# Reordering the first projections and the head stacks of a four-layer graph network

### What is the reference?

```python
def layer(x, f): return x + f(relu(layernorm(x)))
# layer 0: 4 heads of 32; softmax of clipped scores, masked where adj == 0
q, k, v = (h @ W.T + b for W, b in (Wq, Wk, Wv)); s = clip(q @ k.T / sqrt(32), -10, 10)
out = softmax(where(mask == 0, -10, s)) @ v @ Wo.T + bo + h; out = layernorm(out) * gamma + beta
# layer 1: one graph attention head (leaky relu of e_src + e_dst), elu
# layer 2: 4 heads of 32; softmax(where(adj == 0, -inf, q @ k.T / sqrt(32))) @ v @ wo.T + bo
# layer 3: graph attention with 8 heads of 16 and a prior made from adj, W_out
```

### What does the change do?

Layer 0: the loads of `adjT` and of `rows` are issued only once both halves of x have landed. DVE takes the block statistics of half 1 before it applies the norm to half 0, and makes mask 0 between the queries of half 0 and of half 1. PE transposes half 1 right behind the projections of half 0 and projects the values half by half; its wait for `weights_in` moves behind layer 0, and `prepare_weights` moves in DVE's loop from chunk 0 to chunk 3. Layer 2: PE projects half 1's keys and queries ahead of half 0's heads 2 and 3; half 1's stacks use slots 2 and 0 only, the first scores (slot 1) come after its first two heads, and the bias of the values is added after the second row maximum.

```diff
-PREPARE_AT = 1
+PREPARE_AT = 3
-            return slot[(2 + 2 * h + of_q) % 3][:, i * HALF:(i + 1) * HALF]
+            s = 2 * h + of_q
+            if i == 0:
+                return slot[(2 + s) % 3][:, 0:HALF]
+            home, b = slot[0 if of_q else 2], 0 if s & 2 else 1
+            return home[:, b * HALF:(b + 1) * HALF]
...
                 sp.dma_start(xin[:, cs], a["x"][:, cs]).then_inc(S[f"x_in{i}"], 16)
+            sp.wait_ge(S["x_in1"], 16)
...
-                    if s >= 3:
-                        pe.wait_ge(S["q_stacked" if (s - 3) % 2 else "k_stacked"], stacked(i, (s - 3) // 2))
+                    if i == 0 and s >= 3:
+                        pe.wait_ge(S["q_stacked" if (s - 3) % 2 else "k_stacked"], stacked(0, (s - 3) // 2))
+                    if i == 1 and h >= 1:
+                        pe.wait_ge(S["q_stacked" if of_q else "k_stacked"], stacked(1, h - 2) if h >= 2 else H0)
...
+            def first_projections():
+                values = acc[:].rearrange("p i c -> p (i c)")
+                h_transposed(0, 0, slot[2])
+                pe.wait_ge(S["weights0_in"], 2 * 16)
                 for i in range(NH):
+                    project_T(0, slot[0], wT[:, WK, :], i).then_inc(S["k_psum"], 1)
+                    project_T(0, slot[1], wT[:, WQ, :], i).then_inc(S["q_psum"], 1)
+                    if i == 0:
+                        h_transposed(0, 1, slot[2])
+                    last = project_rows(values, hT, wT[:, WV, :], i)
+                last.then_inc(S["v_psum"], 1)
+            def queries_keys():
+                h_transposed(2, 0, slot[2])
+                project_T(2, slot[0], wT[:, 4 + WK, :], 0).then_inc(S["k_psum"], 1)
+                project_T(2, slot[1], wT[:, 4 + WQ, :], 0).then_inc(S["q_psum"], 1)
+                keep_clock(slot[2][:, HALF:HALF + P], WARM)
+                stack_heads(0, range(0, 1))
+                h_transposed(2, 1, slot[2])
+                stack_heads(0, range(1, 2))
+                project_T(2, slot[0], wT[:, 4 + WK, :], 1).then_inc(S["k_psum"], 1)
+                project_T(2, slot[1], wT[:, 4 + WQ, :], 1).then_inc(S["q_psum"], 1)
+                stack_heads(0, range(2, H0))
+                project_values(1)
...
+                    if w < H0:
+                        pe.wait_ge(S["k_stacked"], stacked(1, h))
+                    if w == 0:
+                        pe.wait_ge(S["q_stacked"], H0)
+                    if w == 1:
+                        pe.wait_ge(S["q_stacked"], stacked(1, H0 - 1))
...
-                pe.wait_ge(S["k_stacked"], stacked(1, H0 - 1))
-                pe.wait_ge(S["q_stacked"], stacked(1, H0 - 1))
+                stack_heads(1, range(0, 2))
                 scores(0)
+                stack_heads(1, range(2, H0))
                 scores(1)
...
-            queries_keys(0)
+            first_projections()
+            layer0()
             pe.wait_ge(S["weights_in"], n_weights)
-            layer0()
             layer1()
-            queries_keys(1)
+            queries_keys()
...
-                stacked_keys(0, range(EARLY_HEADS, H0))
+                stacked_keys(0, range(1, 2))
                 upper_parts(1)
+                stacked_keys(0, range(2, H0))
...
+            act.wait_ge(S["x_in1"], 16)
             act.dma_start(rows[:].rearrange("p r c -> p (r c)"),
...
+                    if n == PREPARE_AT:
                         prepare_weights()
                         softplus_start()
...
                 for w in range(UNITS2):
+                    if w < 2:
+                        stacked_queries(1, range(2 * w, 2 * w + 2))
                     row_max(w)
+                    if w == 1:
+                        values(1)
...
+            norm_stats(0, xin)
+            v.wait_ge(S["x_in1"], 16)
+            block_stats(1, xin)
+            norm_apply(0, hx, xin).then_inc(S["h_ready"], 1)
+            half_stats(1)
+            norm_apply(1, hx, xin).then_inc(S["h_ready"], 1)
+            queries0(0)
             layer0_mask(0)
+            queries0(1)
             values(0)
...
-            stacked_queries(0)
+            stacked_queries(0, range(0, 2))
             lower_parts(1)
-            stacked_queries(1)
-            values(1)
+            stacked_queries(0, range(2, H0))
             layer2()
```

More of the change, by code:

```diff
@@ L52 @@
 UNITS2 = T * H0
-EARLY_HEADS = 1
 WARM = 4
@@ L460, in stack_heads @@
                     mm(dst, flat[:, 0:P], parts[:, 1, cs], start=False, stop=True).then_inc(S["stack_psum"], 1)
-            def queries_keys(k):
+            def first_projections():
+                values = acc[:].rearrange("p i c -> p (i c)")
+                h_transposed(0, 0, slot[2])
+                pe.wait_ge(S["weights0_in"], 2 * 16)
                 for i in range(NH):
[L465 to L477, removed]
+                    project_T(0, slot[0], wT[:, WK, :], i).then_inc(S["k_psum"], 1)
[16 more added lines that the diff above has]
+                project_values(1)
             def layer0():
@@ L622, in layer2 @@
                         scores(w + 2)
+                    if w == T_LAG:
+                        pe.wait_ge(S["k_stacked"], stacked(1, H0 - 1))
                     if w >= T_LAG:
@@ L878, in layer1 @@
                 inverse_deviation(1)
-                stacked_keys(0, range(EARLY_HEADS))
+                stacked_keys(0, range(0, 1))
                 h_transposed(2, [1], at=2)
-                stacked_keys(0, range(EARLY_HEADS, H0))
+                stacked_keys(0, range(1, 2))
                 upper_parts(1)
+                stacked_keys(0, range(2, H0))
             def layer2():
@@ L972, in _ @@
                 inverse_deviation(i)
-            act.wait_ge(S["weights0_in"], 2 * 16)
+                h_transposed(0, [i], at=2)
+                if i == 0:
+                    act.wait_ge(S["weights0_in"], 2 * 16)
             for i in range(NH):
-                h_transposed(0, [i], at=2)
                 keys0(i)
@@ L1000, in half_blocks, with block_stats, norm_stats, half_stats @@
                 return range(T) if i is None else range(i * T // 2, (i + 1) * T // 2)
-            def norm_stats(i, src):
-                ts = half_blocks(i)
-                for t in ts:
+            def block_stats(i, src):
+                for t in half_blocks(i):
                     last = v.bn_stats(bnst[:, t, :], src[:, t * P:(t + 1) * P])
                 link(last)
+            def norm_stats(i, src):
+                block_stats(i, src)
+                half_stats(i)
+            def half_stats(i):
+                ts = half_blocks(i)
                 for t in ts:
@@ L1371, in layer3 @@
                     v.tensor_tensor(xs[:, cs], xs[:, cs], slot[0][:, cs], ALU.add).then_inc(S["x_done"], 1)
[L1374 to L1380, removed]
+            v.wait_ge(S["x_in0"], 16)
+            norm_stats(0, xin)
[5 more added lines that the diff above has]
+            queries0(0)
             layer0_mask(0)
+            queries0(1)
             values(0)
```

### Where does the old version spend its time?

How to read it: one execution, slowest core, us unless ns; L and a number is a source line. 1 busy time by engine, 2 the same in 40 slices (tenths; PEclk the granted TensorE clock), 3 DMA queues, 4 the chain that set the end, 5 groups by cost and what they waited for, 6 DMA issues and landing times.

```text
span 325.9 us, 5213 instructions; the slowest of 8 cores (321.9 to 325.9 us)
## 1 busy us (share of the span) xinstructions
PE 270.4 (83%) x2001; PEld 146.1 (45%) x2009; DVE 246.7 (76%) x470; ACT 209.8 (64%) x302; POOL 145.5 (45%) x76
## 2 busy tenths in 40 slices
PE   4585998889776577978889999999999878978665
PEld 4251222113115347956657777777755312322214
DVE  1539697778996839785799888887676899999043
ACT  2213779998752379544489888888232799999602
POOL 4081355673446000007999990000000279999900
PEclk9769999999997857997999999999999979998779
DMA  7993000000001000001430000000000000000001
GB/s 154 268 329 126 2 0 3 0 0 2 0 2 50 17 0 0 2 1 56 139 130 2 2 0 2 2 3 2 2 1 0 0 0 2 0 3 0 0 2 64
DMA packets 3913, 11.15 MB, mean 34 GB/s; under 512 B 688, under 2 KB 944, under 8 KB 3888
## 3 DMA queue, kind: packets, MB, share of 16 engines
q1 hardware_dynamic: 3456, 9.90, 9.9%
q10 hardware_dynamic: 432, 0.92, 1.1%
HBM read 10.29 MB, written 0.52 MB: 33 GB/s over the span
## 4 chain that ended last, share of the span: by engine, by line
PE 50%; DVE 23%; ACT 13%; issue 8%; POOL 4%; DMA 2%; SPq 0%; DVEq 0%; ACTq 0%
PE psum L414 11%; PE psum L589 6%; PE acc L609 5%; PE psum L430 5%; POOL tiles L400 4%; ACT tiles L947 4%; DVE ring L1118 3%; ACT tiles L948 3%; PE psum L577 3%; PE acc L724 3%; PE acc L517 2%; PE acc L577 2%; DMA xin<-in_x 2%; DVE bnst L1006 2%; ACT ring L816 2%
## 5 line engine op out<-in xcount | busy, mean ns | idle before, releaser
L400 POOL TENSOR_TENSOR tiles<-tiles,edge 128x1024 f32<-128x1024 f32 x21 | 49.3, 2386 | 65.4 <-ACT tiles L948 65.4
L381 POOL TENSOR_SCALAR maskB<-v 128x1024 bf16<-128x1024 int32 x8 | 28.9, 3632 | 45.2 <-DVE hn L1031 44.8
L816 ACT ACTIVATE ring<-psum 128x1024 f32<-128x1024 f32 x32 | 32.0, 1019 | 16.3 <-PE psum L501 16.3
L724 PE MATMUL acc<-tiles,v 128*32 128x512 f32 x132 | 36.0, 690 | 4.0 <-POOL tiles L400 4.0
L1255 DVE CUSTOM_DVE_ANT_0 ring<-psum,maskB 128x1024 f32<-128x1024 f32 x32 | 38.7, 1215 | 0.0
L888 ACT ACTIVATE ring<-ring,small 128x1024 f32<-128x1024 f32 x32 | 36.5, 1142 | 2.9 <-DVE small L1255 2.9
L373 POOL TENSOR_TENSOR xs<-xs,tC 128x512 f32<-128x512 f32 x13 | 20.5, 1574 | 32.6 <-DVE tC L1128 32.5
L414 PE MATMUL psum<-ident,ring 128*128 128x128 f32 x256 | 33.4, 273 | 0.0
L414 PEld LDWEIGHTS psum<-ident,ring 128*128 128x128 f32 x256 | 29.4, 141 | 5.7 <-issue 1.8
L1357 DVE SCALAR_TENSOR_TENSOR ring<-psum,vn,edge 128x1024 f32<-128x1024 f32 x24 | 29.2, 1276 | 2.3 <-PE psum L683 1.9
L724 PE MATMUL acc<-ring,v 128*32 128x512 f32 x96 | 28.3, 755 | 2.9 <-DVE ring L1357 2.7
(11 more groups left out here) (245 smaller groups left out, 658.6 us busy)
## 6 DMA issues: line engine op xcount, KB each, us to landing
edge<-in_adjT SPq DMA_DIRECT2D x8, 512.0 KB, 13.6
v<-in_adj SPq DMA_DIRECT2D x8, 512.0 KB, 3.4
rows<-in_rows ACTq DMA_DIRECT2D x1, 640.0 KB, 12.6
xin<-in_x SPq DMA_DIRECT2D x2, 256.0 KB, 5.4
out<-xs SPq DMA_DIRECT2D x2, 256.0 KB, 2.2
wT<-in_matrices SPq DMA_DIRECT2D x1, 320.0 KB, 14.1
wT<-in_matrices ACTq DMA_DIRECT2D x1, 256.0 KB, 4.2
w<-in_L_gnn_W SPq DMA_DIRECT2D x2, 64.0 KB, 13.3
```

The source lines that it names most:

```text
L400: pool.tensor_tensor(tile, tile, edge[:, n % T, :], ALU.mult).then_inc(S["p3_pool"], 1)
L724: last = mm(sums3[32 * h:32 * h + 32, i * HALF:(i + 1) * HALF], v3[:, c, 4 * g + h, :], tile3(n, h)[:, i * HALF:(i + 1) * HALF], start=Fal ...
L816: go(ring[:, u % RING, :], slot[slot0(u)], ACT.Exp, scale=SCALE).then_inc(S["e0_done"], 1)
```

### What were the times without the change?

| what | value |
|---|---|
| median of 3 runs | 328.7 us (326.92 to 329.34) |
| the profiled execution | 327.73 us, span 325.9 us on its slowest core |
| PE busy | 270.4 us (83%) |
| DVE busy | 246.7 us (76%) |
| ACT busy | 209.8 us (64%) |
| GpSimd (POOL) busy | 145.5 us (45%) |
| the chain that ended last | PE 50%, DVE 23%, ACT 13%, issue 8%, POOL 4%, DMA 2% |

### What happened to the run time?

The kernel now needs 0.75% less time.

The change takes 325.85 us (median of 14 runs) against 328.14 us before, a ratio of 0.9925 with an interval of 0.9899 to 0.9951: 2.5 us or 0.75% faster. The forecast was 324.0 us, from terms that add up to 4.5 us.

The account below looks back on a forecast made before the run. The prediction took the starts of layers 0 and 2 to lie on the chain, so their gains should reach the end. Its terms gave 328.7 - 4.0 - 0.5 = 324.2; it predicted 324.0 us, range 321.0 to 327.3.

Parts of the forecast that it names:

- Layer 0's net: Layer 0: first clip 5.5 us sooner, minus 1.5 us for preparing the weights in the loop; net 4 us gained.
- Layer 0's start: Before layer 0's loop: no wait for weights, x sooner, mask 0 earlier; DVE's first clip at about 25 instead of 30.5.
- near 22: PE's first scores in layer 0 near 22 instead of 27.3, since projections, 3.78 us for two, still set the pace.
- Preparing the weights in the loop: Layer 0's loop: about 2.4 us of DVE work moves in, where DVE is close to full; 1.5 us lost.
- That a start's gain reaches the end: Starts of layers 0 and 2: both lie on the chain, so what a start gains or loses should reach the end.
- Layer 2, forecast 0.5 us gained: Layer 2's start: first scores about 3 us sooner, but only 0.5 us gained.
- The reason against a larger gain: Layer 2: four query copies and the value addition still precede the third row maximum on DVE; PE has the same work.
- The strongest way to slower: Delayed adjT loads make masks late, or half clock into layer 0's loop, and layer 2's second scores held up; about 331 us.

### Why was the prediction right, and where its sum was off?

**The main cause.** The kernel is faster because nothing ahead of layer 0's loop waits any longer for weights that layer 0 doesn't use. With TensorE's wait for them put back alone, the changed kernel took 333.5 us instead of 325.9, more than the 328.1 before: that wait is worth more than the whole gain. It needs VectorE's edits beside it. Before, VectorE prepared some of those same weights right ahead of its first clip (the step that it does on each exponentiated score tile of layer 0), and the chain of waits ran through VectorE (start us, us, what):

```profile
26.72 1.20 DVE maskB L1046 x2
27.93 0.20 DVE pair L1082
...
30.28 0.08 DVE beta L1098
...
30.49 0.69 DVE ring L1118
```

An estimate from these rows: with TensorE's wait alone moved, the first clip would still have come near 30.4. That was not tried. With layer 0's edits alone, and layer 2 in its old order, the ratio to before was 0.987 in each of two measurements, 4.2 to 4.3 us.

**Layer 0's net, forecast 4.0 us gained.** The mechanism was right. That the size came out so near is partly luck: the start gained more than forecast and the loop lost more, and the two misses offset each other.

**Layer 0's start, forecast 5.5 us.** The first clip on VectorE came at 24.02 instead of 30.49 on the slowest core, which is 6.5 us, and 7.0 us earlier on the average of eight cores; the first scores came at 19.49, where "near 22" had been forecast. The forecast had taken 3.78 us for two projections at the lower clock; on this core the second pair took 1.88 us, at the upper one. Of TensorE's gain of 7.8 us VectorE kept back a part: masks 1 and 2 took 3.46 us instead of 1.20, with GpSimd's bias adds (2.36 and 2.81 us) now beside them. Before, it was mask 0 that stood beside one of these adds and took 2.82 us. The Trainium skill ("SBUF — State Buffer", "A bandwidth-pool intuition that's wrong (but worth ruling out)") says that of GpSimd and a VectorE operation that uses two ports at the same time one fully blocks. The trace agrees so far that a mask takes 0.68 us alone and two took 3.46 beside these adds; whether a mask is such an operation no run here shows, and moving the adds was not tried.

**Preparing the weights in the loop, forecast 1.5 us.** Too small. On every core the step from the first exponential of chunk 4 to that of chunk 5 (a chunk is one turn of layer 0's loop) grew from 4.06 to at least 6.19 us, and to 7.7 us or more where the granted clock fell meanwhile (0.83 from 36 to 46 us on the slowest core). Without that work, the kernel took 321.5 us and the step 4.04 us: what was put into chunk 3 cost some 4 us of time. On one core, from the first clip to layer 0's last exponential, it cost 2.0 us, or up to 3.0 where the clock fell; the rest of the 4 us is not accounted for, except that none of the eight profiled cores without that work lost its clock in layer 0's loop.

**That a start's gain reaches the end** held in part. Over the eight cores of each of two profiles of the full change, the last exponential of layer 0 came 4.0 and 4.8 us earlier than before, and the span ended about 3 and 3.9 us earlier; the time, which is that of the slowest core, fell by 2.5 us.

**Layer 2, forecast 0.5 us gained.** This term failed. The reason against a larger gain was right: the same copies and the same value addition stand ahead of the third row maximum, and VectorE idles 0.89 us between the first and the second. With layer 2's order alone the kernel took 328.7 us, 1.001 of before: no gain. Added to layer 0's edits it seems to take 1.7 to 1.8 us back, so that the sign was wrong too. In both measurements the ratio was higher with it (0.9925 against 0.987, 0.9923 against 0.9872), but the intervals overlap and the medians of the second pair are 0.1 us apart; the case rests on the executions together, of which 19 of 20 had a core above 323 us with layer 2's new order and 5 of 12 with the old one.

**Where these slow cores come from.** At an equal clock the new order is only 0.07 to 0.15 us longer. TensorE stands idle for about a microsecond at a time at layer 2's start; on some cores the granted clock then falls, and such a core needs 1.5 us more there. A fall in layer 0's loop, which some cores also have, costs 0.9 to 1.6 us there. In four profiles, two of the full change and two of layer 0's edits alone, each core above 323 us (4 of 32) had both. Without the prepared weights, which takes 2.0 us off layer 0 on every core as well, none of 32 core spans exceeded 320.4 us. With TensorE's idle time at layer 2's start filled with idle products (matrix products that nothing reads) none of 48 exceeded 321.1, and the kernel took 322.3 us. The forecast priced one core and took its gain for that of the maximum over eight.

**What stays open.** Why the new order of layer 2 has these slow cores more often is not shown. 11 of 16 profiled cores had the fall at layer 2's start in it and 7 of 16 in the old order, too few to tell a rate. The average profiled core was 1.5 us longer with the new order, of which layer 2's start accounts for 0.5 us; the rest lies in stages whose instructions are the same in both kernels. Nor is it shown why of two cores with the same idle times, 1.01 and 0.9 us, one loses its clock and the other does not. The filled idle time also shortened layer 3, by 1.1 us on average, and whether it would do as much for the old order was not tried.

**The strongest way to slower** named late masks, a clock at half in the loop and held-up second scores. All three occurred, and were smaller than the gain: masks 1 and 2 took 2.3 us longer, though beside GpSimd's adds and not for late loads; the clock cost 0.9 to 1.6 us on some cores; the second scores came 0.89 us late.

### What carries over to other kernels?

A wait for everything at the head of a program belongs behind the first stage that can do without it, and so does the work of every engine that uses what is waited for; but look at what then moves into the loop in its place, and price that by the step of the loop, not by its own busy time alone. Where the time is that of the slowest core, read the spans of all cores over several executions: two stages whose clock falls on some cores make a slow core where both falls meet, and with eight cores most executions can have one. Filling TensorE's idle time ahead of one such stage was worth 3.3 us here, more than the whole reordering.

### What was not expected of the hardware?

Which cores lose the clock at a given place differs from core to core and from one profile to the next, though their instructions are the same: the stretch at layer 2's start took 18.84 or 20.35 us, with a few cores near 19.2. On two cores of one execution TensorE was busy alike (4.13 and 4.11 of 6.00 us) with the same idle times, and the granted clock over the stretch was 0.77 on the one and 1.00 on the other. The Trainium skill ("TensorE: Matmul & The Clock Gate", "Part 1: The HAM clock gate") says that the window in which the chip watches TensorE's activity runs freely and is not reset when a kernel starts. The traces are in keeping with that, as one program has both values on cores of one execution, but they do not show the window. Filling an idle stretch of TensorE with 22 records of idle products instead of 8 went with a granted clock over it of 1.00 on the slowest core, where it had been 0.77, and with 3.3 us less time.
